# Graph attention block on eight cores: the first attention·y product as three split products

## The edit

The plain f32 A @ y of group 0 (12 products) becomes three split matmuls each. This needs a low part of y (four subtractions on VectorE, from PSUM), a high part of the transposed attention (a copy on ScalarE) and its low part (a subtraction on VectorE). y of group 0 is stored as fp32r, and its extra column is copied apart in f32. The y tile 2 of group 1 goes in front of this product. Two of GpSimd's bias adds no longer wait for the attention of group 0. Group 1's A @ y stays plain f32.

```diff
--- before.py
+++ after.py
@@ -98,7 +98,7 @@
         xT_hi = [sb(f"xT_hi{g}", [P, KC, TOK], F32R) for g in range(GROUPS)]
         xT_lo = [sb(f"xT_lo{g}", [P, KC, TOK], F32R) for g in range(GROUPS)]
         xb = [sb(f"xb{g}", [P, TILES, HID]) for g in range(GROUPS)]
-        y_sb = [sb(f"y_sb{g}", [P, TILES, YW]) for g in range(GROUPS)]
+        y_sb = [sb(f"y_sb{g}", [P, TILES, YW], F32R if g == 0 else F32) for g in range(GROUPS)]
         normed = [sb(f"normed{g}", [P, TILES, HID]) for g in range(GROUPS)]
         w2n_sb = normed[-1][:, 0:KC, :]
         products = sb("products", [P, HID])
@@ -136,6 +136,9 @@
         type_flag = sb("type_flag", [1, 1], I32)
 
         t_rel = row_kept
+        y_lo = [w1T_hi[:, t, :] for t in range(KC)] + [w1T_lo[:, 0, :]]
+        row_col = sb("row_col", [P, TILES])
+        attnT_hi, attnT_lo = (flat[:].rearrange("p k d -> p (k d)")[:, 0:TOK] for flat in (w2T_hi, w2T_lo))
 
         SIDES = 2
         t_dep = sb("t_dep", [DEP, HID + TYPES])
@@ -202,6 +205,8 @@
         z_done, z_ready = sem("z_done"), sem("z_ready")
         y_done, y_ready = sem("y_done"), sem("y_ready")
         row_ready = sem("row_ready")
+        y_lo_ready, row_col_ready = sem("y_lo_ready"), sem("row_col_ready")
+        first_attnT_hi_ready, first_attnT_lo_ready = sem("first_attnT_hi_ready"), sem("first_attnT_lo_ready")
         rel_done = sem("rel_done")
         neg_mask_ready = sem("neg_mask_ready")
         soft_step = sem("soft_step")
@@ -366,10 +371,11 @@
             def bias_tile(g, t):
                 nc.gpsimd.tensor_tensor(xb[g][:, t, :], xb[g][:, t, :], wo_b_sb[:], ALU.add).then_inc(xb_ready, 1)
 
-            pool.wait_ge(attn_ready, 2)
             for g in range(GROUPS):
                 pool.wait_ge(xn_in[g], 16)
                 for t in range(TILES):
+                    if g == 0 and t == 2:
+                        pool.wait_ge(attn_ready, 2)
                     bias_tile(g, t)
             for n in range(TILES):
                 pool.wait_ge(var_ready, n + 1)
@@ -443,6 +449,7 @@
                 act.wait_ge(attnT_done, g)
 
                 act.wait_ge(h_done, KC * g)
+                act.wait_ge(first_attnT_lo_ready, 1)
                 nc.scalar.activation(attnT[:], att_ps[:].rearrange("p t n -> p (t n)"),
                                      ACT.Identity).then_inc(attnT_ready, 1)
 
@@ -486,9 +493,11 @@
             z_part(1, 1)
             z_part(1, 2)
             y_tile(1, 0)
+            act.wait_ge(first_attnT_ready, 2 * (NODES // SQUARE) ** 2)
+            nc.scalar.activation(attnT_hi, attnT[:], ACT.Identity).then_inc(first_attnT_hi_ready, 1)
             y_tile(1, 1)
+            y_tile(1, 2)
             relu_part(0)
-            y_tile(1, 2)
             y_tile(1, 3)
             exp_part(1)
             act.wait_ge(act_warmed, 1)
@@ -594,6 +603,11 @@
                     dve.wait_ge(w2c1_ready, c)
                 nc.vector.scalar_tensor_tensor(out=products[:], in0=c1_row_ps, scalar=1.0, in1=w2n_sb[:, c, :],
                                                op0=ALU.mult, op1=ALU.mult, accum_out=w2c1[:, c:c + 1]).then_inc(w2c1_ready, 1)
+            for t in range(TILES):
+                dve.wait_ge(y_ready, t + 1)
+                nc.vector.tensor_tensor(y_lo[t], row_ps[:, t, 0:HID], y_sb[0][:, t, 0:HID].bitcast(F32),
+                                        ALU.subtract).then_inc(y_lo_ready, 1)
+            nc.vector.tensor_copy(row_col[:], row_ps[:, :, HID:HID + 1].rearrange("p t o -> p (t o)")).then_inc(row_col_ready, 1)
             dve.wait_ge(adj_in, 16)
             dve.wait_ge(type_cols_zeroed, 1)
             nc.vector.tensor_reduce(type_cols[:, 0:1], adj_sb[:], AX.XYZ, ALU.max).then_inc(type_col_ready, 1)
@@ -637,11 +651,16 @@
                         nc.vector.transpose(attnT[:].rearrange("p (t n) -> p t n", n=P)[j:j + SQUARE, :, i:i + SQUARE],
                                             attn[i:i + SQUARE, :, j:j + SQUARE]).then_inc(first_attnT_ready, 1)
 
+            def first_attnT_low():
+
+                dve.wait_ge(first_attnT_hi_ready, 1)
+                nc.vector.tensor_tensor(attnT_lo, attnT[:], attnT_hi.bitcast(F32),
+                                        ALU.subtract).then_inc(first_attnT_lo_ready, 1)
+
             def first_soft_part():
 
-                dve.wait_ge(y_ready, TILES)
-                nc.vector.tensor_scalar(row_term[:], y_sb[0][:, :, HID:HID + 1].rearrange("p t o -> p (t o)"), c1c2[:, 0:1],
-                                        None, ALU.add).then_inc(row_ready, 1)
+                dve.wait_ge(row_col_ready, 1)
+                nc.vector.tensor_scalar(row_term[:], row_col[:], c1c2[:, 0:1], None, ALU.add).then_inc(row_ready, 1)
                 dve.wait_ge(row_ready, 1)
                 nc.vector.tensor_tensor(row_kept[:], adj_sb[:, 0],
                                         row_term[:].rearrange("p (t o) -> p t o", o=1).to_broadcast([P, TILES, NODES]),
@@ -686,6 +705,7 @@
             dve.wait_ge(attn_zeroed, 1)
             attn_part(0)
             first_transpose()
+            first_attnT_low()
             h_split(0)
             last_soft_part()
 
@@ -924,7 +944,8 @@
                 if g == 0:
                     pe.wait_ge(m_lo_ready, KC)
                 else:
-                    pe.wait_ge(y_ready, TILES)
+                    pe.wait_ge(y_lo_ready, TILES)
+                    pe.wait_ge(row_col_ready, 1)
                 for k in range(KC):
                     pe.wait_ge(x_lo_ready[g], k + 1)
                     mm = product(z_ps[g][:, c, :], m_hi[:, k, o], m_lo[:, k, o], xT_hi[g][:, k, :], xT_lo[g][:, k, :],
@@ -965,17 +986,29 @@
                 mm.then_inc(attnT_done, 1)
 
             def h_chunk(g, c):
+                n = slice(c * P, (c + 1) * P)
                 for t in range(TILES):
                     o = slice(t * P, (t + 1) * P)
-                    mm = nc.tensor.matmul(col_ps[:, c, o], y_sb[g][:, t, c * P:(c + 1) * P], attnT[:, o],
-                                          start=True, stop=True)
+                    if g == 0:
+                        nc.tensor.matmul(col_ps[:, c, o], y_lo[t][:, n].bitcast(F32), attnT[:, o], start=True, stop=False)
+                    mm = nc.tensor.matmul(col_ps[:, c, o], y_sb[g][:, t, n].bitcast(F32), attnT[:, o],
+                                          start=(g > 0), stop=True)
                 return mm
 
+            def first_h():
+
+                pe.wait_ge(first_attnT_lo_ready, 1)
+                pe.wait_ge(y_lo_ready, TILES)
+                for c in range(KC):
+                    n = slice(c * P, (c + 1) * P)
+                    for t in range(TILES):
+                        o = slice(t * P, (t + 1) * P)
+                        mm = product(col_ps[:, c, o], y_sb[0][:, t, n], y_lo[t][:, n], attnT_hi[:, o], attnT_lo[:, o],
+                                     True, True)
+                    mm.then_inc(h_done, 1)
+
             def h_part(g):
-                if g == 0:
-                    pe.wait_ge(first_attnT_ready, 2 * (NODES // SQUARE) ** 2)
-                else:
-                    pe.wait_ge(attnT_ready, g)
+                pe.wait_ge(attnT_ready, g)
                 pe.wait_ge(y_ready, TILES * (g + 1))
                 for c in range(KC):
                     if g >= 1:
@@ -1018,7 +1051,7 @@
             def constant_term():
 
                 pe.wait_ge(w2c1_ready, KC)
-                pe.wait_ge(y_ready, 1)
+                pe.wait_ge(row_col_ready, 1)
                 nc.tensor.matmul(c12_sum_ps, ones[:], c12[:], start=True, stop=True).then_inc(c12_sum_done, 1)
 
             y_by_chunk(0)
@@ -1033,9 +1066,9 @@
             pe.wait_ge(c1c2_ready, 1)
             y_tile(1, 0)
             y_tile(1, 1)
-            h_part(0)
+            y_tile(1, 2)
+            first_h()
             rel_part(1)
-            y_tile(1, 2)
             y_tile(1, 3)
             untyped_ahead = pe.mark_branch_hint_location()
             pe.wait_ge(wo_lo_ready, 1)
```

## The computation

```python
hi = x @ W1[:384] + dep_emb[adj] @ W1[384:] + W1_b      # per pair of nodes i, j
hj = x @ W2[:384] + dep_emb[adj] @ W2[384:] + W2_b
relevance = sum(hi * hj, axis=-1)
A = softmax(where(adj != 0, relevance, -1e9), axis=2)
h = relu((A @ x) @ gcn_w + gcn_b)
out = layernorm(x + h @ Wo_w + Wo_b)
```

## The kernel as it stood

| | |
|---|---|
| time, median of 3 runs (us) | 69.31 (67.71 to 70.16) |
| profiled execution: time, span of its slowest core (us) | 67.71, 65.9 |
| busy: TensorE matmul (PE), weight load (PEld) | 58.0 us (88%), 54.1 us (82%) |
| busy: VectorE (DVE), ScalarE (ACT), GpSimd (POOL) | 41.4, 32.3, 27.1 us |
| chain that ended last: PE, DVE, DMA | 75%, 9%, 8% |
| granted TensorE clock, all cores | 0.979 to 0.997 |
| PE busy from 26.0 to 56.8 us | 30.8 of 30.8 us |

### One profiled run, no edit

One profiled execution on the slowest core, in us unless ns is written; L12 is line 12 of the kernel. 1 busy time (PEld: TensorE's weight loads), 2 busy tenths in 40 slices (PEclk: granted clock), 3 DMA queues, 4 the chain that ended last, 5 costly groups with the idle time before them and its releaser, 6 DMA issues.

```text
span 65.9 us, 1170 instructions; the slowest of 8 cores (64.8 to 65.9 us)
## 1 busy us (share of the span) xinstructions
PE 58.0 (88%) x401; PEld 54.1 (82%) x401; DVE 41.4 (63%) x124; ACT 32.3 (49%) x68; POOL 27.1 (41%) x37
## 2 busy tenths in 40 slices
PE   3996499999999999999999999999999999996000
PEld 3995489899998888898889999999999999994000
DVE  1040357689988400068199149995889999699940
ACT  0800443338179592440943278032793579818400
POOL 5406043467339969000049999600001787011000
PEclk9999999999999999999999999999999999999975
DMA  0894999999999996300000000000000030370643
GB/s 0 167 216 118 264 279 314 292 346 326 357 313 329 243 144 265 157 5 0 0 0 10 0 5 0 0 0 0 0 0 10 0 119 0 123 245 0 238 158 91
DMA packets 4534, 8.46 MB, mean 128 GB/s; under 512 B 621, under 2 KB 3502, under 8 KB 4526
## 3 DMA queue, kind: packets, MB, share of 16 engines
q1 hardware_dynamic: 4160, 7.97, 40.3%
q10 hardware_dynamic: 366, 0.40, 2.4%
HBM read 6.79 MB, written 1.57 MB: 127 GB/s over the span
## 4 chain that ended last, share of the span: by engine, by line
PE 75%; DVE 9%; DMA 8%; issue 1%; ACT 1%; SPq 1%; DVEq 0%
PE row_ps L859 10%; PE row_ps L861 10%; PE row_ps L860 10%; DMA w1T_sb<-in_w21T_dram 8%; PE col_ps L970 8%; PE att_ps L957 5%; PE row_ps L880 3%; DVE res L703 3%; DVE stats L708 3%; PE col_ps L861 3%; PE row_ps L889 3%; PE row_ps L884 3%; PE col_ps L860 3%; PE col_ps L859 3%; PE col_ps L898 2%; PE col_ps L901 2%
## 5 line engine op out<-in xcount | busy, mean ns | idle before, releaser
L367 POOL TENSOR_TENSOR xb<-xb,wo_b_sb 128x384 f32<-128x384 f32 x8 | 8.4, 1090 | 7.6 <-DVE attn L627 7.6
L409 ACT ACTIVATE y_sb<-row_ps 128x386 f32<-128x386 f32 x8 | 3.6, 491 | 5.1 <-PE row_ps L861 5.1
L376 POOL TENSOR_TENSOR rstd<-var_eps,minus_half 128x1 f32<-128x1 f32 x4 | 2.3, 572 | 8.9 <-DVE var_eps L724 8.9
L866 PE MATMUL col_ps<-ones 128*128 128x128 f32 x24 | 5.0, 399 | 1.0 <-DVE ones L531 1.0
L970 PE MATMUL col_ps<-attnT,y_sb 128*128 128x128 f32 x48 | 5.7, 275 | 0.0
L970 PEld LDWEIGHTS col_ps<-attnT,y_sb 128*128 128x128 f32 x48 | 5.6, 192 | 0.0
L866 PEld LDWEIGHTS col_ps<-ones 128*128 128x128 f32 x24 | 4.8, 309 | 1.0 <-DVE ones L531 1.0
L681 DVE TENSOR_TENSOR h_lo<-h_sb,h_hi 128x512 fp32r<-128x512 f32 x6 | 4.8, 808 | 0.3
L354 POOL TENSOR_TENSOR gcn_lo<-gcn_sb,gcn_hi 128x384 fp32r<-128x384 f32 x3 | 3.6, 1216 | 3.0 <-ACT gcn_hi L417 3.0
L677 DVE CAST h_hi<-h_sb 128x512 fp32r<-128x512 f32 x4 | 3.3, 815 | 2.4 <-ACT h_sb L455 2.4
L703 DVE TENSOR_TENSOR res<-row_ps,xb 128x384 f32<-128x384 f32 x8 | 4.4, 550 | 0.5 <-PE row_ps L1010 0.5
(11 more groups left out here) (125 smaller groups left out, 157.7 us busy)
## 6 DMA issues: line engine op xcount, KB each, us to landing
xb<-in_xn_dram SPq DMA_DIRECT2D x2, 768.0 KB, 13.9
out_dram<-normed SPq DMA_DIRECT2D x7, 192.0 KB, 1.9
xT_sb<-in_xT_dram SPq DMA_DIRECT2D x3, 256.0 KB, 7.2
xT_sb<-in_xT_dram SPq DMA_DIRECT2D x1, 768.0 KB, 9.3
w1T_sb<-in_w21T_dram SPq DMA_DIRECT2D x3, 192.0 KB, 6.3
gcn_sb<-in_gcn_w_dram SPq DMA_DIRECT2D x3, 192.0 KB, 7.0
normed<-in_w2n_dram SPq DMA_DIRECT2D x1, 576.0 KB, 8.2
wo_sb<-in_wo_w_dram SPq DMA_DIRECT2D x1, 576.0 KB, 11.7
```

The lines of the kernel that those rows point to most:

```text
L367: nc.gpsimd.tensor_tensor(xb[g][:, t, :], xb[g][:, t, :], wo_b_sb[:], ALU.add).then_inc(xb_ready, 1)
L866: nc.tensor.matmul(col_ps[:, 0, 0:P], ones[:], ones[:], start=True, stop=True)
```

## Forecast, written ahead of the run

The prediction took TensorE, busy without a gap, as the bound: 1.0 to 1.35 us more for the product, nothing for the moved y tile, nothing given back. From 67.7 us it forecast 69.1 us, range 67.0 to 71.2 us.

## Timing with the edit

Change in run time: +2.3%.

| | before | after |
|---|---|---|
| all runs: median, lowest to highest (us) | 69.51, 67.71 to 70.84 (12 runs) | 70.77, 69.34 to 72.54 (12 runs) |
| ratio of after to before | | 1.0228, 95% interval 1.0194 to 1.0263 |
| profiled execution: time, span of the slowest core (us) | 67.71, 65.9 | 69.37, 67.6 |
| busy on the slowest core: PE, PEld, DVE, ACT, POOL (us) | 58.0, 54.1, 41.4, 32.3, 27.1 | 59.2, 55.0, 44.4, 33.0, 26.8 |

The kernel became slower by 2.3%. The medians of all runs hold executions in which some cores were granted a lower clock; the ratio compares the executions without that, 3 of the 12 before and 2 of the 12 after.

The account below looks back on a forecast made before the run.

Parts of the forecast that it names:

- 1.0 to 1.35 us more for the product: First A @ y on TensorE: 36 split matmuls, each as long as its 128-column load, take 3.7 to 4.0 us, before 2.68 us.
- The way in which it would not have been slower: First A @ y: loads hide wholly, 0.058 us a split matmul, 2.1 us in all, 0.6 us gained, end about 67.1 us.
- The worse case: First A @ y: short split matmuls stream no faster than f32, 0.22 us each, 8 us, about 73 us in all.
- The y tile only changes place and covers the new work: Ahead of the first A @ y: its 1.6 us on TensorE end at 38.8 us, the attention's preparation at about 38.6 us.
- the sum: What TensorE gains or loses where the change acts, as the chain of waits runs along it: 1.0 to 1.35 us more.
- Nothing is given back later: Behind the product: no time is regained, TensorE doesn't wait for VectorE's shorter splits of h; the end moves 1.0 to 1.35 us.
- the last step: Whole kernel: from the profiled execution's 67.7 us to a forecast of 69.1 us, slower by 1 to 2%.
- within 2%: Whole kernel: outcome within 2% of the time before, chance 0.55.
- 0.55 against 0.38: Whole kernel: chances given to a change within 2% and to slower by over 2%; faster by over 2% had 0.07.

## Afterwards

### Why the prediction was wrong, and where it was right

The main cause of the outcome is the weight load. The three split matmuls each load 128 columns of weights and stream only 128 columns behind them, and the load ends last: they start 0.11 us apart, as the two passes of the plain f32 product do. The first A @ y went from 24 such passes to 36 matmuls, from 2.68 to 3.97 us, on TensorE, along which the chain of waits runs. That is 1.29 of the 1.37 us by which the chain grew from the first product of z to its end. With 64 weight columns in place of 128 the distance fell to 0.06 us; with 64 moving columns in place of 128 it stayed at 0.11 us; with only the product put back to plain f32 the kernel took 1.0045 times as long as before (interval 1.0000 to 1.0091), against 1.0228 for the whole change.

- "1.0 to 1.35 us more for the product": right, 1.29 us. The price of a load was worked out from its records at two widths (188 ns for 128 columns, 138 ns for 64), and the distance came out as estimated, 0.10 to 0.11 us. (36 times 0.10 is 3.6 us, so the low end should have been 0.9 us and not 1.0.) The Trainium skill, TensorE: Matmul & The Clock Gate, section LDWEIGHTS (loading the stationary operand), has a load take columns / 1.2 ns, 107 ns for 128 columns. The runs agree nearly: where the load ends last the matmuls came 0.11 us apart.
- The way in which it would not have been slower, loads hidden behind the stream and 0.6 us gained: it didn't happen with 128 moving columns. It is what happened, to 0.50 us, when the two operands were swapped, so that the attention was the weight tile and 384 columns of y were streamed behind each load. The worse case, 0.22 us for each split matmul, didn't happen either.
- "The y tile only changes place and covers the new work": right in the main. The low attention was ready at 38.87 us, the y tile ended at 39.41 us; with the y tile put back behind the relevance TensorE waited 1.09 us. The output product that follows took 0.08 us longer than before, which the sum had at nothing; with the y tile put back that was gone, and why is not shown.
- "Nothing is given back later": right; the first subtraction that splits h fell from 1.38 to 0.69 us, and the time from the second A @ y to the end stayed at 11.93 us.
- What failed is the last step, "from the profiled execution's 67.7 us I predict 69.1 us, slower by 1 to 2%", with "within 2%" as the likeliest case. First, the level: 67.7 us was the lowest run of before, while the median of its runs was 69.3 us then and 69.5 us over all 12; 69.1 us lies below that median, so as a time it told of no slowdown at all, and the median after was 70.77 us. The increase should have been added to the same kind of number that the result is given in: from the lowest run before to the lowest after it was 67.71 to 69.34 us, and 69.1 us was 0.2 us short of that. That the range up to 71.2 us held the median after is owed to its width. Second, the size: 2.28% (1.94 to 2.63%) was measured, 1.55 us, where the sum gave 1.0 to 1.35 us, 1.5 to 2.0% of 67.7 us. (The two halves of the last step don't fit each other either: 69.1 us is 1.4 us and 2.1% above 67.7 us, and not 1 to 2%.) The trace accounts for 1.37 us: 1.29 us for the product, near the upper end, and the 0.08 us behind it; the other 0.18 us stay open. The border of 2% ran right beside the estimate, and 0.55 against 0.38 for the two sides of it leaned to the wrong one.

### What to carry to other kernels

Count a product in slots of TensorE, the distances between its matmuls, each as long as the longer of its weight load and its stream. At 128 moving columns a pass of plain f32 and a split matmul both cost 0.11 us, and splitting makes 3 out of 2. At 384 columns the loads hide, and splitting wins. The kernel before has one plain f32 product of 384 moving columns, next to three split matmuls of 386 (start us, us, what):

```profile
9.29 0.65 PE att_ps L907 x2
9.93 0.52 PE col_ps L898 x3
```

So two passes of plain f32 take 0.65 us there, and three split matmuls 0.52 us. Before splitting a narrow product, ask whether the wide operand can be the moving one. And add a sum of differences to the median that will be compared, not to the best run.

### What the runs showed of the hardware that was not expected

TensorE's clock fell in two kernels that differ little from the one after. In the first the 36 split matmuls streamed 64 moving columns in place of 128. The product ran at full clock on core 0 with TensorE's row busy throughout, and right behind it the clock fell to the lower of the two levels, 1.2 GHz. The windows of core 0 (start and end, us; busy us and instructions of PE, PEld, DVE, ACT and POOL; granted clock, DMA share, GB/s), the product, then the relevance and what follows:

```profile
38.70:42.60 3.90, 3.90 (x42) 3.86 (x42) 1.83 (x4) 1.83 (x4) 1.08 (x2) 1.00 0.00 0
42.60:45.00 2.40, 2.40 (x49) 2.28 (x46) 1.20 (x3) 1.20 (x2) 0.00 (x0) 0.54 0.00 0
```

```profile
42.44 2.42 PE att_ps L978 x48
```

The relevance took 2.42 us in place of 1.55 us. On five of the eight cores the time from the start of the relevance to the A @ y of group 1 was 11.34 to 11.63 us, in place of 10.03 to 10.12 us on the other three; on two of the five the clock fell already in the last matmuls of the product. This is why that kernel took 1.0435 times as long as before although its product took no longer. In the second kernel the y tile in front of the product was put back behind the relevance, so that a wait of 1.09 us went ahead of the product, and two cores fell to half the clock in the middle of the product; the chain of core 0:

```profile
39.67 0.12 PE col_ps L881
39.79 0.21 PE col_ps L879
39.99 0.22 PE col_ps L880
40.21 0.21 PE col_ps L881
```

At half the clock the matmuls come 0.21 us apart in place of 0.11 us. The stream of 128 columns would take about 0.12 us there, an estimate of twice 0.058 us, so the load of the weights still ends last and slows with the clock too. In the kernel after, whose product streams 128 columns and has no wait ahead, all eight cores kept the full clock through this stretch. What brought the clock down in the two kernels stays open: in the same executions three and six of the eight cores kept the full clock there with the same work.
